# Exchanging the homes of two product buffers and moving two stages to the end of the way up in a fused embedding, long-convolution and feed-forward kernel

## The edit

The first product's result moves to `xv` and the second's to `px`; `full` and `h1t` are laid out anew (`h1t` now lies over the first buffer of `full`). Both spectrum halves come ahead of the last four groups of the way up. The patches and rows of the item after the next are made around the last group, in banks 5 and 2 to 4. Pair 2 of the down tiles moves from bank 4 to bank 7, which pair 0 has too. VectorE's norm comes right after the first product. The matrix products, and the number of instructions of each kind, stay as they are.

```diff
--- before.py
+++ after.py
@@ -54,7 +54,7 @@
 
 PAIRS = ((2, (4, 5)), (1, (3, 2)), (0, (0, 1)))
 PAIR_AT = {2: 1, 1: 2, 0: 3}
-DOWN_BANK = {2: 4, 1: 5, 0: 7}
+DOWN_BANK = {2: 7, 1: 5, 0: 7}
 
 
 ROW_BANK = (0, 1, 6)
@@ -240,7 +240,7 @@
             pass
         px = sb("px", [128, 4 * NQ * D])
 
-        full_all = sb("full", [128, 3 * CH + 2 * NPATCH])
+        full_all = sb("full", [128, 4 * CH])
         st = sb("st", [T, NT, 6])
         mv1 = sb("mv1", [T, NT, 2])
         va1 = sb("va1", [T, NT])
@@ -264,15 +264,15 @@
         rowe = ids_all[V:V + FR, :].rearrange("p (b c) -> p b c", b=B)
         hb = (h_even[0:T, :].rearrange("p (t c) -> p t c", t=NT), h_odd[:, :, :])
 
-        full = full_all[:, 0:4 * CH].rearrange("p (b c t) -> p b c t", b=2, c=2)
-        h1t = full_all[:, 3 * CH:3 * CH + 2 * NPATCH].rearrange("p (k t) -> p k t", k=2)
+        full = full_all[:, :].rearrange("p (b c t) -> p b c t", b=2, c=2)
+        h1t = full_all[:, 0:2 * NPATCH].rearrange("p (k t) -> p k t", k=2)
         nb2 = va2[:, 1, :]
         vf = vf_all[0:T, :].rearrange("p (j r q c) -> p j r q c", j=2, r=2, q=NQ)
         yt = vf_all[:, NT * D:NT * D + 2 * L].rearrange("p (h t) -> p h t", h=2)
         uc = uc_all[:, :].rearrange("p (m t) -> p m t", m=6)
         half = 2 * NQ * D
-        xf = tuple(z[0:T, 0:half].rearrange("p (r q c) -> p r q c", r=2, q=NQ) for z in (px, xv))
-        room = tuple(z[0:T, half:2 * half] for z in (px, xv))
+        xf = tuple(z[0:T, 0:half].rearrange("p (r q c) -> p r q c", r=2, q=NQ) for z in (xv, px))
+        room = tuple(z[0:T, half:2 * half] for z in (xv, px))
 
         frames_in = xv[0:NF, 0:V + 2 * KF + 1]
         iotar, dftw, wnd = frames_in[:, 0:V], frames_in[:, V:V + 2 * KF], frames_in[:, V + 2 * KF:V + 2 * KF + 1]
@@ -309,6 +309,13 @@
                 return at0[:, 1, m, :, :]
             return at1_lo[:, m - 4, 2:L + 2].rearrange("p (c t) -> p c t", c=2)
 
+
+        def patch_bank(i):
+            return 5 if i else 0
+
+        def row_bank(i, j):
+            return 2 + j if i else ROW_BANK[j]
+
         def gate_banks(g):
             return (2, 4)[g % 2]
 
@@ -413,23 +420,21 @@
             def patches_up(i):
                 pe.wait_ge(s.xp_in, 16 * i + 16)
 
-                if i == 1:
-                    pe.wait_ge(s.h_done, 3)
-                elif i:
-                    pe.wait_ge(s.f1_done, 8 * (i - 2) + 7)
+                if i:
+                    pe.wait_ge(s.vf_done, 6 * (i - 1) + 4)
                 for m in range(2):
                     for k in range(KP // 128):
-                        o = mm(bk[:, 0, m * NPATCH:(m + 1) * NPATCH], w1[:, k, m * 128:(m + 1) * 128], xp[:, k, :],
+                        o = mm(bk[:, patch_bank(i), m * NPATCH:(m + 1) * NPATCH], w1[:, k, m * 128:(m + 1) * 128], xp[:, k, :],
                                start=(k == 0), stop=(k == KP // 128 - 1))
                     o.then_inc(s.h1_ready, 1)
 
             def rows(i):
                 pe.wait_ge(s.onehot_done, 3 * i + 3)
 
-                if i >= 2:
-                    pe.wait_ge(s.f1_done, 8 * (i - 2) + 8)
+                if i:
+                    pe.wait_ge(s.vf_done, 6 * i)
                 for t in range(NT):
-                    dst = bk[0:T, ROW_BANK[t // 2], (t % 2) * D:(t % 2 + 1) * D]
+                    dst = bk[0:T, row_bank(i, t // 2), (t % 2) * D:(t % 2 + 1) * D]
                     if t == 0:
                         pe.wait_ge(s.h1_done, 2 * i + 2)
                     n = min(max(NPATCH - t * T, 0), T)
@@ -449,10 +454,6 @@
 
             def turn_front(i):
 
-                if i:
-                    pe.wait_ge(s.vf_done, 6 * i)
-                if i >= 2:
-                    pe.wait_ge(s.out_rows_done, 3 * (i - 2) + 1)
                 for j in range(3):
                     pe.wait_ge(s.ln1_done, 6 * i + 2 * j + 2)
                     turn_pair(j, 2 + j).then_inc(s.xt_ready, 1)
@@ -494,10 +495,7 @@
             def inverse(i, j):
                 if j == 0:
 
-                    if i + 1 < B:
-                        pe.wait_ge(s.h_done, 3 * (i + 1) + 3)
-                    else:
-                        pe.wait_ge(s.f1_done, 8 * i)
+                    pe.wait_ge(s.f1_done, 8 * i)
                 pe.wait_ge(s.pw_done, 28 * i + 14 * (j + 1))
                 for q in range(NQ):
                     for k in range(2):
@@ -547,8 +545,10 @@
                 if t == 4:
                     pe.wait_ge(s.fc2_split, 2)
 
-                    if c + 1 < B:
-                        pe.wait_ge(s.vf_done, 6 * (c + 1) + 4)
+                    pe.wait_ge(s.f1_done, 8 * c + 8)
+                if t == 0:
+
+                    pe.wait_ge(s.out_rows_done, 3 * c + 1)
                 for k in range(8):
                     if t == 4:
                         pe.wait_ge(s.at_lo, 8 * c + k + 1)
@@ -624,17 +624,13 @@
             spectrum_v(0, 1)
             pe.wait_ge(s.loads_mats, MATS)
 
+            patches_up(1)
+            rows(1)
             for i in range(B):
                 c, n = i - 1, i + 1
 
-                if n < B:
-                    patches_up(n)
                 if i:
-                    down(c, 4)
-                if n < B:
-                    rows(n)
-                if i:
-                    for t in (5, 3, 2, 0):
+                    for t in (4, 5, 3, 2, 0):
                         down(c, t)
                 if n < B:
                     turn_front(n)
@@ -662,9 +658,13 @@
                 up(i, 2, 4)
                 if n < B:
                     spectrum_v(n, 0)
-                up(i, 4, 8)
-                if n < B:
                     spectrum_v(n, 1)
+                up(i, 4, 7)
+                if n + 1 < B:
+                    patches_up(n + 1)
+                up(i, 7, 8)
+                if n + 1 < B:
+                    rows(n + 1)
             for t in (4, 5, 3, 2, 0, 1):
                 down(B - 1, t)
 
@@ -696,10 +696,10 @@
 
                 act.wait_ge(s.h_ready, 3 * i)
                 if i >= 2:
-                    act.wait_ge(s.at_lo, 8 * (i - 1))
+                    act.wait_ge(s.at_lo, 8 * (i - 2) + 7)
                 act.wait_ge(s.h1_ready, 2 * i + 2)
                 for m in range(2):
-                    A(h1t[:, m, 0:NPATCH], bk[:, 0, m * NPATCH:(m + 1) * NPATCH], ACT.Silu, bias=b1[:, m:m + 1]
+                    A(h1t[:, m, 0:NPATCH], bk[:, patch_bank(i), m * NPATCH:(m + 1) * NPATCH], ACT.Silu, bias=b1[:, m:m + 1]
                       ).then_inc(s.h1_done, 1)
 
             def rows(i):
@@ -711,7 +711,7 @@
                     act.wait_ge(s.res_norm_done, 6 * (i - 1))
                 for j in range(3):
                     act.wait_ge(s.h_ready, 3 * i + j + 1)
-                    A(hb[i % 2][:, 2 * j:2 * j + 2, :], bk[0:T, ROW_BANK[j], :].rearrange("p (t c) -> p t c", t=2), ACT.Copy
+                    A(hb[i % 2][:, 2 * j:2 * j + 2, :], bk[0:T, row_bank(i, j), :].rearrange("p (t c) -> p t c", t=2), ACT.Copy
                       ).then_inc(s.h_done, 1)
 
             def apply1(i):
@@ -829,12 +829,11 @@
 
             act.wait_ge(s.fc1_fold, 2)
             A(fc1[:, 0], fc1_raw, ACT.Copy).then_inc(s.fc1_split, 1)
+            patches(1)
+            rows(1)
+            apply1(1)
             for i in range(B):
                 n = i + 1
-                if n < B:
-                    patches(n)
-                    rows(n)
-                    apply1(n)
                 if i == 0:
                     act.wait_ge(s.fc2_raw, 1)
                     A(fc2[:, 0].rearrange("p a n -> p (a n)"), scale, ACT.Copy).then_inc(s.fc2_split, 1)
@@ -859,9 +858,14 @@
                 residue(i, 2, NT)
                 if n < B:
                     spectrum_v(n, 0)
-                silu(i, 4, 8)
-                if n < B:
                     spectrum_v(n, 1)
+                silu(i, 4, 7)
+                if n + 1 < B:
+                    patches(n + 1)
+                silu(i, 7, 8)
+                if n + 1 < B:
+                    rows(n + 1)
+                    apply1(n + 1)
 
         @block.vector
         def _(dve):
@@ -1077,9 +1081,9 @@
 
                         dve.wait_ge(s.vf_done, 6 * i + 3 + 3 * j)
                         if j == 0:
+                            dve.wait_ge(s.vf_ready, 6 * i + 6)
+                        else:
                             dve.wait_ge(s.f1_ready, 8 * i)
-                        else:
-                            dve.wait_ge(s.vf_ready, 6 * i + 6)
                         o = v.tensor_tensor(x, bc(re, 1, 2), k(0, 3), ALU.mult)
                     elif n == 1:
                         o = v.tensor_tensor(t3, bc(im, 1, 2), k(0, 3), ALU.mult)
@@ -1169,14 +1173,14 @@
             for i in range(B):
                 c, n = i - 1, i + 1
                 product(i, 0, 0, 14)
-                product(i, 1, 0, 4)
                 if n < B:
                     norm1(n)
+                product(i, 1, 0, 2)
+                if n < B:
+                    shift1(n)
```

(4 more changed lines are left out.)

## The computation

```python
def tok(x):      # patches -> rows
    h = silu(einsum('blk,kd->bld', patchify(x), W1) + b1)
    return einsum('bld,de->ble', h, W2) + b2
# h = concat(tok(x), txt(x_txt)): 196 + 512 rows of 256
# the attention in place of which the convolution stands, on layernorm(h):
#   u = short_conv(x @ W_in + b_in); v = one third of u times another
#   out = irfft(rfft(v) * conj(rfft(filter))) + bias; gated by the last third; @ W_out
h = h + attn(layernorm(h))
h = h + ffn(layernorm(h))      # silu(z @ fc1 + b) @ fc2 + b, weights dequantized
```

## The kernel as it stood

| What | Value |
| --- | --- |
| time, median of 3 runs | 812.62 us (811.25 to 813.99) |
| the profiled execution's own time | 812.47 us |
| its span in the profile | 810.4 us |
| TensorE matmul busy | 715.0 us, 88% |
| TensorE weight load busy | 667.1 us, 82% |
| VectorE busy | 539.6 us, 67% |
| ScalarE busy | 301.1 us, 37% |
| GpSimd busy | 253.6 us, 31% |

### One profiled run, no edit

The page is one execution under the profiler, slowest core; times in us unless marked ns, Lnnn a source line. Parts: engine busy times, 40 slices in busy tenths (PEclk is TensorE's granted clock), DMA queues, the critical chain, the costliest instruction groups (busy, mean ns, idle before and its releaser), DMA issues.

```text
span 810.4 us, 10801 instructions
## 1 busy us (share of the span) xinstructions
PE 715.0 (88%) x4400; PEld 667.1 (82%) x4400; DVE 539.6 (67%) x914; ACT 301.1 (37%) x480; POOL 253.6 (31%) x137
## 2 busy tenths in 40 slices
PE   7777863999799997999799979999799979998797
PEld 5766752989798997899798979899789979897687
DVE  7976688665948394848766594839484876658401
ACT  1314133174215712373217421571237321740270
POOL 0200121545023801363214502380136322451170
PEclk9878895999999998999999999999899999998799
DMA  9600020001000011001000100001100000000001
GB/s 231 217 8 1 1 110 30 1 1 37 15 22 2 1 37 36 1 1 38 24 13 1 37 15 22 1 1 37 36 1 1 1 25 11 1 2 21 16 1 36
DMA packets 10074, 22.16 MB, mean 27 GB/s; under 512 B 855, under 2 KB 6851, under 8 KB 9386
## 3 DMA queue, kind: packets, MB, share of 16 engines
q1 hardware_dynamic: 9660, 20.22, 8.1%
q10 hardware_dynamic: 366, 1.27, 0.5%
HBM read 15.66 MB, written 5.80 MB: 26 GB/s over the span
## 4 chain that ended last, share of the span: by engine, by line
PE 53%; DVE 36%; ACT 5%; issue 4%; POOL 1%; DMA 0%; POOLq 0%; SPq 0%; ACTq 0%; DVEq 0%
PE banks L539 15%; PE banks L505 9%; PE banks L472 8%; PE banks L408 5%; PE banks L516 5%; PE banks L557 5%; DVE px L1085 3%; PE banks L446 3%; DVE px L1083 3%; ACT uc L748 2%; DVE st L983 2%; DVE xv L1085 2%; DVE xv L1083 2%; DVE zt L1035 1%; ACT ln L727 1%
## 5 line engine op out<-in xcount | busy, mean ns | idle before, releaser
L539 PE MATMUL banks<-zt,fc 128*128 128x354 f32 x768 | 132.9, 331 | 3.5 <-DVE zt L1035 2.2
L539 PEld LDWEIGHTS banks<-zt,fc 128*128 128x128 f32 x768 | 126.4, 192 | 7.0 <-DVE zt L1035 4.4
L472 PE MATMUL banks<-xt,win 128*128 128x356 f32 x576 | 106.4, 339 | 10.6 <-DVE uc L1057 8.9
L472 PEld LDWEIGHTS banks<-xt,win 128*128 128x128 f32 x576 | 97.0, 193 | 14.6 <-DVE uc L1057 12.1
L748 ACT ACTIVATE uc<-banks,gbias,small 128x708 f32<-128x708 f32 x48 | 45.1, 940 | 143.4 <-PE banks L472 143.4
L408 PE MATMUL banks<-vt,dft 118*118 118x512 f32 (+1 forms) x432 | 81.8, 347 | 3.7 <-DVE vt L877 3.7
L1083 DVE TENSOR_TENSOR px<-vf,kf 118x1536 f32<-118x1536 f32 x8 | 22.7, 2842 | 92.0 <-PE banks L539 86.7
L446 PE MATMUL banks<-small,ln 118*128 118x118 f32 x192 | 34.9, 340 | 55.0 <-ACT ln L727 51.3
L557 PE MATMUL banks<-fc,at 128*118 128x256 f32 x576 | 82.5, 295 | 0.0
L1054 DVE SCALAR_TENSOR_TENSOR uc<-banks,small,uc 128x708 f32<-128x708 f32 x48 | 45.7, 953 | 54.1 <-ACT uc L748 54.1
L408 PEld LDWEIGHTS banks<-vt,dft 118*118 118x118 f32 x432 | 68.4, 185 | 16.0 <-DVE vt L877 3.8
(11 more groups left out here) (157 smaller groups left out, 1294.3 us busy)
## 6 DMA issues: line engine op xcount, KB each, us to landing
out<-res SPq DMA_DIRECT2D x21, 236.0 KB
xp<-in_x SPq DMA_DIRECT2D x8, 588.0 KB, 4.4
setup<-in_fc_q SPq DMA_DIRECT2D x2, 1024.0 KB, 6.3
setup<-in_fc_scales SPq DMA_DIRECT2D x2, 1024.0 KB, 8.6
proj<-in_proj SPq DMA_DIRECT2D x2, 635.2 KB, 14.3
ids<-in_ids SPq DMA_DIRECT2D x8, 128.0 KB, 4.2
w<-in_w SPq DMA_DIRECT2D x1, 768.0 KB, 10.5
vf<-in_win SPq DMA_DIRECT2D x1, 768.0 KB, 16.7
```

Source lines behind the costliest of these rows:

```text
L472: o = mm(bk[:, gate_banks(g) + c, 0:CH + 2], win[:, wp, k, m * 128:(m + 1) * 128], xt[:, xq, k, c * CH:c * CH + CH + 2], start=(k == 0 and ...
L539: o = mm(bk[:, up_banks(m), 0:CH][:, ch, :], fc1[:, wp, k, m * 128:(m + 1) * 128], zt[:, xq, k, ch * CH:(ch + 1) * CH], start=(k == 0 and ...
```

## A guess before measuring

TensorE was taken to bound the kernel but for a hole at each batch-item boundary. Gains of 45 us at six boundaries, some 4 at the first and 3 at the last item, less 1 to 1.5 a boundary, gave 768 us, 757 to 786.

## On the chip

The kernel now needs 4.8% less time.

With the change the kernel takes 773.9 us (median of 4 runs, 773.05 to 774.41), where the kernel before takes 812.89 us beside it (811.25 to 813.99): a ratio of 0.9521, 95% interval 0.9502 to 0.954. The profiled execution has a span of 772.2 us, 38.2 us less than before.

The account below looks back on a forecast made before the run.

Parts of the forecast that it names:

- the hole goes and the low clock behind it: Between batch items, TensorE's 4.93 us standstill and about 2.6 us at low clock vanish: 7.5 us at six boundaries, 45.
- new waits: At each boundary, patches behind GpSimd's subtraction and down tile 0 behind pair 2's store; with VectorE's slowing, 1 to 1.5 us off.
- the earlier first product: On VectorE, the first product waits only for the second spectrum half, starting at some 450.5 instead of 454.19: 3.7 us earlier.
- the norm's place: In VectorE's queue, two multiplies of the second product precede the norm's shift instead of nine operations: about 5 us saved.
- that contention: VectorE's first product runs beside four GpSimd subtractions and slows; with new waits, 1 to 1.5 us a boundary taken off.
- the first boundary gives some 4 us: At the first boundary between batch items, counted apart from the six others: a gain of some 4 us.
- the last item gives some 3 us: At the last batch item, counted apart from the boundaries: a gain of some 3 us.

## Afterwards

### Why the prediction was right, and where it was not

The main cause of the measured 39 us: TensorE stood still for 4.9 us (the hole) at each of six boundaries between batch items, 29.4 us in six waits, and then worked at a granted clock of 0.62, because the norm of the next item's rows stood deep in VectorE's queue, among the operations of the second product. With the norm and its shift moved ahead and nothing else changed, the kernel before took 771.1 us in place of 811.9, no more than the whole change takes (773.9 us). With the whole change but for that move it took 815.2 us.

- Forecast: the hole goes and the low clock behind it, 7.5 us at each of six boundaries, less 1 to 1.5 us for new waits. This was right: each boundary is 7.1 us shorter, 42.65 us in all. The new waits were smaller than taken off: 0.3 us a boundary can be seen, ahead of the rows, for the patches' activation. The slower first product cost TensorE nothing at the boundary shown, since ScalarE's apply of the norm ended at 461.96, 1.4 us before TensorE came to the transposes at 463.40.
- Forecast: the shift comes sooner by 3.7 us for the earlier first product and 5 us for the norm's place. This split was wrong. The product did begin 3.6 us sooner, but four of GpSimd's subtractions now ran beside it and it took 18.7 us in place of 15.6, so that 0.5 us was left; the norm's place brought 7.2 us, what the seven operations and one finish take that no longer stand ahead of the shift. With the buffers exchanged and the spectrum halves moved alone the kernel took 810.5 us against 811.9, 0.2% less. The forecast named that contention and took it off the total as a guess, but did not charge it to the earlier start, where it belongs.
- Forecast: the first boundary gives some 4 us. This step failed: it lost 5.05 us. There the first product waits for the second spectrum half that it did not need before, and starts at 107.57 in place of 103.54. The transposes come 2.8 us sooner, but the gates behind them need the transposed rows, which stand behind both products and a dequantization on VectorE, and behind ScalarE's copy of the dequantized weights. TensorE stood still for 4.99 us ahead of the gates, which began 2.28 us later than before and, at the lower clock, took 6.71 us in place of 3.94: 2.28 + 2.77 is the loss. The forecast followed the chain to the transposes and not to the next thing that TensorE needed of VectorE.
- Forecast: the last item gives some 3 us. It gave 2.68 up to the end of its inverse. The gain goes with the earlier first product: the buffers and spectrum halves alone gave 2.08 there, the norm's move alone nothing. The way out after that, which the forecast had not looked at, took 2.08 us more: the new bank of pair 2 of the down tiles, which the way up uses too, brings a wait of 2.98 us there, in place of two of 0.95 and 1.03. With the old bank for the last item that wait went, but the granted clock fell to 0.65 right behind the two short ones and the span was the same (772.4 us). It fell there too with the buffers and spectrum halves moved alone, where the bank is the old one, so this loss is not settled.
- In sum: about 45 + 4 + 3, less the 6 to 9 taken off, is 43 to 46, and 768 us was forecast; measured were 42.65 - 5.05 + 2.68 - 2.08 = 38.2 us of span. The boundaries gave 4 to 7 us more than the 36 to 39 left for them, as the new waits were small; what was missed are the two ends of the program, 9 us at the first boundary and 2 at the last item's way out. That the time came within 6 us of the forecast is in part luck: these misses went opposite ways.

Lines of the chains of waits at the first boundary (start us, us, what), of the kernel after and below it of the kernel before:

```profile
107.57 1.76 DVE xv L1087
...
140.26 2.21 DVE setup L1191
...
144.31 0.56 ACT xt L737
...
144.89 1.77 DVE xt L1032 x3
...
146.71 6.71 PE banks L473 x24
```

```profile
103.54 1.76 DVE px L1083
...
137.76 6.67 PE banks L505 x24
144.43 3.94 PE banks L472 x24
```

In the kernel after, the chain from the first multiply to the transposed rows (xt) is VectorE's work, but for 2.4 us of ScalarE's copies, so a late start of the first product arrives at the gates. In the kernel before, the gates followed the inverse (L505), and the rows were ready earlier. With the norm moved alone the first product began at 103.84 and the gates, which there too waited for the rows, at 143.06: 3.7 us sooner both, and the first boundary lost 1.42 us in place of 5.05.

### What to carry to other kernels

When an engine waits for the end of a chain of others, look first at what stands ahead of the chain's short operations in another engine's queue: moving a 2.6 us norm ahead of four operations, and its shift ahead of seven, of work that nobody yet waited for was worth 5% here, more than starting the long work sooner. Before paying for an earlier start with exchanged buffers and shared banks, see what else runs in the time that it moves into. And size the first and the last turn of a software pipeline by themselves, since there the same reordering meets other waits.

### What the runs showed of the hardware

An operation of VectorE with two inputs and a subtraction of GpSimd that overlap take nearly the sum of their times. In the kernel after, the addition at L1094 takes 2.48 us beside GpSimd, and the same addition of the second product, with GpSimd still, 0.95 us; GpSimd's subtraction takes 1.73 us alone and 7.42 us for three there, 2.47 each. 0.95 + 1.73 is 2.68, so they hardly overlap. By the Trainium skill ("SBUF — State Buffer", "Who interferes with whom") the two engines share a pair of ports under an exclusive lock, for which a VectorE instruction with two inputs in SBUF contends with a GpSimd instruction that reads SBUF. The trace agrees: 2.48 us is near the sum, not near the longer of the two. The operation ahead of it (L1092), which began 0.12 us before GpSimd did, took its usual 0.96 us.

A hole of 2.85 us in TensorE, with a wait of 0.75 us shortly ahead of it, cost nearly as much as one of 4.93: the windows behind either have a granted clock of 0.62. From the first transpose to the inverse took 6.82 us behind the longer hole, 7.2 us behind the shorter (488.34 to 495.50 in its timeline) and 4.03 us without one. So a hole that is only shortened may give back little: the kernel with the norm's move undone had the shorter hole, and its boundaries took 87.6 us each, where 87.8 us was the figure with the longer one and 80.7 without.
